# One paired unit in place of two, a last block split at three quarters, and one store for blocks 0 to 6

**Profile.** How to read it: one execution, slowest core, us unless ns; L and a number is a source line. 1 busy time by engine, 2 the same in 40 slices (tenths; PEclk the granted TensorE clock), 3 DMA queues, 4 the chain that set the end, 5 groups by cost and what they waited for, 6 DMA issues and landing times.

```text
span 394.0 us, 2368 instructions
## 1 busy us (share of the span) xinstructions
PE 269.8 (68%) x848; PEld 139.2 (35%) x848; DVE 319.4 (81%) x239; ACT 62.8 (16%) x87; POOL 8.0 (2%) x14
## 2 busy tenths in 40 slices
PE   0991000000049999990299999999999959999796
PEld 0871000000034444440254444444454434444343
DVE  0014999999998999999989999999999999798602
ACT  1680000000011112110031121121121111111011
POOL 0002000000001000000000000000001000000000
PEclk9995555555559999996599999999999999999999
DMA  7999999999999999999999999999999999999993
GB/s 261 427 390 420 422 422 421 423 422 421 422 423 418 423 421 422 422 423 421 410 407 408 409 410 409 408 409 410 410 409 410 409 391 353 330 372 325 401 374 104
DMA packets 39037, 155.52 MB, mean 395 GB/s; under 512 B 2897, under 2 KB 6993, under 8 KB 30066
## 3 DMA queue, kind: packets, MB, share of 16 engines
q1 hardware_dynamic: 37536, 151.00, 96.3%
q10 hardware_dynamic: 1490, 4.38, 2.9%
HBM read 146.99 MB, written 8.39 MB: 394 GB/s over the span
## 4 chain that ended last, share of the span: by engine, by line
DMA 71%; DVE 22%; PE 5%; SPq 1%; issue 1%; ACT 0%; DVEq 0%; ACTq 0%
DMA ring<-_itok_Bx4096x_dram 71%; DVE W L219 11%; DVE W L240 5%; PE acc L318 4%; DVE odd L240 4%; DVE W L245 1%; DVE odd L236 1%; SPq L157 0%; PE acc L293 0%; SPq L168 0%; ACT yT L379 0%; ACT WT L363 0%; DVE y L256 0%; PE turn L286 0%; DVEq L234 0%
## 5 line engine op out<-in xcount | busy, mean ns | idle before, releaser
L318 PE MATMUL acc<-xT,WT 128*128 128x512 f32 x512 | 227.0, 599 | 3.3 <-ACT WT L363 3.3
L219 DVE SCALAR_TENSOR_TENSOR W<-ring,coef,W 128x2048 f32<-128x2048 int32 x64 | 150.5, 2351 | 16.0 <-POOL W L194 5.8
L318 PEld LDWEIGHTS acc<-xT,WT 128*128 128x128 f32 x512 | 96.5, 193 | 116.5 <-issue 112.1
L240 DVE SCALAR_TENSOR_TENSOR W<-ring,coef,W 128x1024 f32<-128x1024 int32 (+1 forms) x80 | 85.6, 1070 | 11.8 <-DMA ring<-_itok_Bx4096x_dram 8.8
L286 PE MATMUL turn<-ident,W 128*128 128x128 f32 x64 | 11.7, 350 | 105.3 <-DVE W L219 100.3
L240 DVE SCALAR_TENSOR_TENSOR odd<-ring,coef,odd 128x1024 f32<-128x1024 int32 (+1 forms) x75 | 79.8, 1064 | 0.0
L379 ACT ACTIVATE yT<-acc,b_col 128x512 f32<-128x512 f32 x32 | 22.0, 687 | 186.7 <-PE acc L318 186.7
L286 PEld LDWEIGHTS turn<-ident,W 128*128 128x128 f32 x64 | 10.1, 184 | 106.7 <-issue 83.2
L363 ACT ACTIVATE WT<-turn,zp_sum 128x1024 f32<-128x1024 f32 (+1 forms) x9 | 9.2, 1019 | 126.0 <-PE turn L286 126.0
L267 PE MATMUL turn<-ident,y 128*128 128x128 f32 x128 | 18.0, 299 | 11.0 <-DMA y<-in_x_dram 10.2
L293 PEld LDWEIGHTS acc<-ident,yT 128*128 128x128 f32 x128 | 15.8, 142 | 14.6 <-issue 12.7
(11 more groups left out here) (13 smaller groups left out, 6.3 us busy)
## 6 DMA issues: line engine op xcount, KB each, us to landing
ring<-_itok_Bx4096x_dram SPq DMA_DIRECT2D x128, 1024.0 KB, 10.3
y<-in_x_dram SPq DMA_DIRECT2D x4, 2048.0 KB, 15.8
out_dram<-y SPq DMA_DIRECT2D x1, 4096.0 KB, 22.3
out_dram<-y SPq DMA_DIRECT2D x1, 3072.0 KB, 27.1
W<-in_L_cond_weight_dram ACTq DMA_DIRECT2D x2, 1024.0 KB, 29.5
W<-in_L_cond_weight_dram ACTq DMA_DIRECT2D x4, 512.0 KB, 7.7
out_dram<-y SPq DMA_DIRECT2D x4, 256.0 KB, 2.3
WT<-in_itok_Bx_dram ACTq DMA_DIRECT2D x1, 128.0 KB
```

What stands on the lines that cost most here:

```text
L219: nc.vector.scalar_tensor_tensor(out=w_part(g), in0=tile_view(t)[:, 0, :], scalar=coef[:, i0:i0 + 1], in1=w_part(g), op0=ALU.mult, op1=ALU ...
L240: nc.vector.scalar_tensor_tensor(out=to, in0=ints, scalar=coef[:, i:i + 1], in1=to, op0=ALU.mult, op1=ALU.add).then_inc(summed, 1)
L318: mm = nc.tensor.matmul(acc[:, q, :], WT[:, m % 2, k, :], xT[:, k, q * BANK:(q + 1) * BANK], start=(k == 0), stop=(k == KT - 1))
```

**Old kernel.**

| what | before |
|---|---|
| time, median of three runs | 394.87 us |
| the profiled execution's own time, and its span | 395.76 us, 394.0 us |
| VectorE busy | 319.4 us (81%) |
| TensorE matmuls busy | 269.8 us (68%) |
| ScalarE busy | 62.8 us (16%) |
| DMA | 155.52 MB, mean 395 GB/s |
| the chain that ended last | DMA 71%, VectorE 22%, TensorE 5% |

**Computes.**

```python
# x (32, 64, 1024) f32; wq (32, 1024, 1024) int32; bq (32, 1024) int32; zp (32,) int32
dW = jnp.einsum('i,ijk->jk', scale * wscale, wq.astype(f32)) + jnp.dot(scale, zp.astype(f32))
W = weight + dW
db = jnp.einsum('i,ij->j', scale * bscale, bq.astype(f32)) + jnp.dot(scale, zp.astype(f32))
b = bias + db
out = x + jnp.einsum('bsi,oi->bso', x, W) + b
```

**Patch.**

`PAIRED` goes from 2 to 1: blocks 0 and 1 stay a paired unit, and blocks 2 to 7 are single units. The last block's first piece has 768 columns, in tiles of two matrices (0.75 MB), and its second has 256, in tiles of eight matrices (1 MB). The output of blocks 0 to 6 is stored by one transfer of 7 MB instead of one of 4 MB and one of 3 MB; the four stores of the last block stay.

```diff
-PAIRED = 2
+PAIRED = 1
...
-    pieces = [(u, 0, IN) for u in range(LAST)] + [(LAST, 0, IN // 2), (LAST, IN // 2, IN // 2)]
+    pieces = [(u, 0, IN) for u in range(LAST)] + [(LAST, 0, 3 * IN // 4), (LAST, 3 * IN // 4, IN // 4)]
...
-            store(0, 2 * PAIRED)
-            store(2 * PAIRED, NB - 1)
+            store(0, NB - 1)
...
-            sp.wait_ge(stored, 16 * (2 + Q))
+            sp.wait_ge(stored, 16 * (1 + Q))
```

**Forecast.** It took DMA to pace paired units and VectorE single ones; TensorE's start at 361.5 plus 28, 1.7, 1 and 5.5 for the ending gave 397.7 against a span of 394.0, so 398.5 us by the timer, range 395.0 to 402.0.

**After the run.** The kernel now needs 1.1% more time.

The change made the kernel slower: 399.37 us, median of four runs (399.12 to 399.94), against 394.61 us for four of the kernel before (394.14 to 395.92). The ratio is 1.011, with a 95% interval of 1.008 to 1.014. The profiled execution took 399.28 us, with a span of 397.5. It stands 3.5 us above the profiled execution of before, which was one of the longer ones of its kernel; so the two traces account for 3.5 of the 4.8 us.

The account below looks back on a forecast made before the run.

Parts of the forecast that it names:

- VectorE paces the single units: Blocks as singles: two cost about 83.5 us against 80 as a pair, so block 6 is summed at 326.4, not 322.9.
- TensorE waits 2 us for the larger first piece: Last block: 768 columns whole at 359.5; the wait and 2 us more of turn and eviction put TensorE's start at 361.5.
- The second wait: TensorE's wait before the last block's second piece: from 2.4 us to 1 us, the quarter being summed by 375.
- the slow start of 1.7 us: Slow first instructions after a wait, 8.70 us for 16, not 7.0: they move to the last block's first piece.
- The store of 7 MB drains by 391: Output of blocks 0 to 6: begins near 363, drains behind the loads by 391, ahead of the last block's stores.
- The sum: End of kernel: 361.5 + 28 + 1.7 + 1 + turns back, last eviction and last store of 5.5 gives 397.7.
- The one large store: One 7 MB store for blocks 0 to 6: begins later, near 363, with no term in the forecast's sum.

**Why the prediction was right in its time and wrong in its end.**

The prediction was 398.5 us and slower; 399.37 us was measured, against 394.6 before. That the number came so close is luck: the steps behind it were off in both directions. The main cause of the loss is that the transfers, not the products, came to set the end. The last quarter of the last block's columns is read in 1 KB runs at 168 GB/s, where the halves had come in 2 KB runs at 352. Single units had already made the loads some 2.5 us late, and 8 MB of stores stand behind those loads. With six of those megabytes left out the kernel took 396.5 us, 2.9 less; with the products made to end 0.9 us earlier it took 399.5, no less. What is left, 1.5 us over the 394.98 us of the kernel before in the same set of runs, is not the drain of the stores: without those six megabytes the end came 2.7 us after the last copy, as before the change (2.8).

- **VectorE paces the single units, which makes block 6's sum 3.5 us late.** The direction was right; the pace was not VectorE's. The sum came 2.5 us late (325.4 for 322.9). The forecast priced two single blocks by 64 passes of 1.28 us (its terms add to 83.2 us, not 83.5). But passes start 1.20 us apart when tiles lie ready, and in the steady flow it starts each tile some 0.16 us later than that, waiting for it: the loads pace the single units, at 409 GB/s at a DMA share of 1.03, where the paired ones had 421. By these two rates the 33.6 MB of two blocks take 2.3 us longer, an estimate near the 2.5 us measured; no run changed the rate or VectorE's passes alone. At the end of block 3 the sums stood 4.0 us back (198.47 for 194.45); block 4 gave 1.3 of it back, since the first single block after a pair takes longer, and before the change that was block 4 (43.7 against 42.4 us). One paired unit alone took 397.2 us against 395.0, so this part of the change costs about 2 us.
- **TensorE waits 2 us for the larger first piece and starts it at 361.5.** It started at 360.5, for another reason. The piece was summed at 357.0, not 359.5, and TensorE was not waiting for it: it came late out of block 6. It had started that block 2.5 us later and after a wait of 9.84 us, at a granted clock of about half (0.50 between 325 and 330 us, that is 1.2 of 2.4 GHz, and 1.00 before the wait). The Trainium skill ("TensorE: Matmul & The Clock Gate", Part 1) says that a matmul engine left idle falls to 1.2 GHz and that work brings 2.4 GHz back; the trace agrees in both levels. Keeping TensorE at work in that wait brought the products forward by 0.9 us and the time by nothing.
- **The second wait shrinks, and the slow start of 1.7 us moves to the first piece.** The second wait, for the last block's second piece, shrank: between the products of the two pieces lay 0.8 us, although the quarter of 256 columns was summed at 380.3 and not by 375. No slow start came at the first piece; the granted clock stayed at 1.00 there. It came in block 6, whose first 32 products took 15.23 us in place of 14.00. From the start of the last block's product to the end of the last copy it took 31.9 us (360.5 to 392.4), where it had taken 35.7 (355.5 to 391.2). So the split does what it can do for TensorE: alone, it brought the last copy forward by 2 us.
- **The store of 7 MB drains by 391, ahead of the last block's stores.** This is the step that failed. It left out what 256 columns do to the loads, and took only VectorE's time for the pieces (1.01 and 0.48 us a pass, which was right). The last tile came at 376.5 (before: 367.6), and 8.4 MB at 420 GB/s take 20 us from there, which gives 396.5; the span was 397.5. The large store landed at 392.6, behind the last copy, and the four stores after it took 4.9 us instead of 2.3. The split alone shows it without the added single units: the last tile came at 374.3, the last copy 2 us earlier than before, and the kernel was slower at 397.2 us.
- **The sum.** Its 397.7 us came out 0.2 us above the span, by luck, because errors cancelled. With the 2.8 us that lay between the last copy and the end before the change, it had the copies end at 394.9, 2.5 us too late; and 5.1 us passed behind them, 2.3 more than that.
- **The one large store** was rightly given no cost of its own. With halves restored and the large store kept, the kernel took 397.1 us, as with the pairing alone (397.2).

By medians the pairing alone costs 2.2 us, the split alone 2.3, and the whole change 4.8; by the ratios to the kernel before 1.9, 1.4 and 4.3. So they add up roughly, no closer than that. How the pairing's 2.5 us reach the end is seen with the last block in halves: the last addition of the second half's sum begins at 373.5 in place of 370.4, and TensorE waits for it. With the split at three quarters they reach it through the loads. With the split alone the last tile came at 374.25 and the span ended at 395.8, 21.6 us later; in the whole change it was 376.55 and 397.5, 20.9 us later; with TensorE kept at work 376.50 and 397.4, 20.9 us later again, although the products ended 0.9 us earlier. No run moved the loads alone.

**What to carry to other kernels.**

Cutting the last piece smaller shortens the work behind the last load, but it also shortens the runs that the loads read; look at the rate of those loads and at what is queued behind them before counting the gain. Where bulk stores stand behind the loads, the end is the later of two sums: last product plus a small store, and last load plus all the bytes stored. A chain that ends at the last instruction hides the second sum; compare the time between the last copy and the end of the span with what one small store takes. And before an engine is called the pace of a stage, see whether it starts its passes closer together when its input lies ready.

**What the runs showed of the hardware.**

- The rate of the loads fell with the length of a run, steeply below 4 KB. From rate and share, the time of one engine for a run can be estimated: 8 KB runs, 421 GB/s at a DMA share of 1.01, so 16 x 1.01 x 8192 / 421 gives about 314 ns; 4 KB runs, 409 GB/s at 1.03, about 165 ns; 2 KB runs, 352 GB/s at 1.01, about 94 ns; 1 KB runs, 168 GB/s at 0.83, about 81 ns. So from 2 KB to 1 KB a run got hardly cheaper. The rest of the gap is the share below 1: the engines were not always busy, although the issue of the last of these loads had begun at 354.8. From halves to the quarter the runs were shortened at the same spacing (4 KB), with eight matrices in a tile for four; which of length, spacing and number slows them was not tried.
- The Trainium skill ("DMA: Bandwidth & Descriptors", the table at its head) names 512 B as the smallest transfer for full rate; here, loads in runs of 1 KB reached 168 of some 420 GB/s, and the measurement decides.
- The granted clock fell to 0.50 in the wait of 9.84 us and had not fallen at the end of one of 3.42 us before the change. The length of a wait does not decide it by itself: before the change the clock was also at 0.50 from 373 to 375 us, when TensorE had idled 1.61 and 0.78 us with 0.66 us of work between them, and 16 products took 8.70 us in place of 7.03.
